# The decay of a selective scan kept in its PSUM bank instead of an SBUF ring

## The chip, the cores and the metric

The kernel runs on one core of one Trainium2 chip. The metric is the device time of one execution in microseconds (us), from the first to the last instruction. Lower is better.

## What is computed

The input is x of 4 sequences x 1024 tokens x 128 features, in float32. Two blocks follow each other, each behind a layer norm and with a residual.

The first is a state-space mixer with 8 heads. For each head, 32 inner channels and 16 states:

```python
xz = einsum('blhd,hde->blhe', layernorm(x) by heads, W_in)     # xin, z
xc = silu(causal conv of 4 taps over xin + conv_b)
dtr, Bm, Cm = split(einsum(xc, W_xp))
dt = softplus(dtr * W_dt + b_dt);  A = -exp(A_log)
h_t = exp(dt_t * A) * h_{t-1} + (dt_t * x_t) * B_t             # the scan over tokens
y_t = sum_n h_t * C_t
out = (y + Dp * xc) * silu(z) projected by W_out
```

The second is a mixture of 8 experts (128 to 256 to 128, relu) with a softmax over the two largest router logits. All experts are computed and weighted by their gates.

## The kernel before

The 4096 tokens are cut into 8 chunks of 512 tokens (`TOK`). The scan of a chunk runs over 32 channels (`DI`), one tile of 128 partitions (8 heads x 16 states) by 512 tokens per channel. So there are 256 channel tiles in all. For channel tile i of a chunk the engines do this:

- TensorE broadcasts dt from `stack` into the bank `ps_dt[i % 2]` and dt*x into the bank `ps_dx[i % 2]` (`bcast`, L604 to L615; w is 0 for dt and 1 for dt*x). Below they are called dt(i) and dx(i).
- ScalarE takes exp(-A * dt) out of `ps_dt` into the SBUF ring `decay`, 8 tiles deep (`decays`, L442).
- VectorE multiplies `ps_dx` by B into `drive` (`drives`, L774) and runs the scan, `state <- decay, drive` (`scan`, L782).
- GpSimd multiplies the state by C into `prod` (`product`, L367).
- TensorE sums four products at a time into `ps_y` (`y_group`, L617).

The chunks are pipelined. In one step of the outer order, `step(ca, cb, cc, cd, par)`, chunk cb runs its 32 scans while the projections, convolution and softplus of the next chunk (ca, "stage a") and the output projection, norm, router and experts of the chunks before (cc and cd, "stage c") are worked in between. Nothing of this is scheduled at run time. Each engine has its own instruction list, written out slot by slot from tables: `PE_AT`, `ACT_AT`, `DVE_AT`, `POOL_AT`, `ROUTE_AT`, `HIDDEN_AT` and so on give the slot i (for VectorE the half slot j = 2i or 2i + 1) at which a piece of side work stands. Each engine executes its list in order and stops at a semaphore wait until it is met.

On VectorE the list of slot i is: `drives(i + 1)`, side work with even j, `scan(i)`, side work with odd j.

On TensorE the list of slot i is, with `LOOK` = 3: dt(i + 3), dx(i + 1), a `y_group` in every fourth slot, then the side work of the slot. In `bcast` the matmul dt(n) waits for `s_de >= n - 1`, which is the exp of tile n - 2, and dx(n) waits for `s_dr >= n - 1`, the drive of tile n - 2. These are the tiles that had the same bank.

Of the kernel before, what the change touches and what calls it, by code (L numbers as in the profile page):

```python
# [29 lines left out]
ACT = mybir.ActivationFunctionType  # L30
AX_X = mybir.AxisListType.X

P = 128
# [3 lines left out]
DI = NT * NS * NQ  # L37
# [4 lines left out]
TOK = 512  # L42
# [3 lines left out]
EPS = 1e-5  # L46
XP = 1 + 2 * N
RING = 8
LOOK = 3
BIG = 3.0e38  # L50


# [2 lines left out]

PE_AT = dict(turn=4, in0=5, in1=6, in2=7, in3=8, dtr=9, dt0=10, dt1=11, b=16, c=25, y=3, out=5,
             turn2=8, route=9)


ACT_AT = dict(norm=3, xnT=4, xin0=5, xin1=6, z0=7, z1=9, silu=9, dtr=9, sp00=10, sp01=12, sp02=12,
              sp03=14, sp10=14, sp11=15, sp12=16, sp13=23, b=22, c=28, pc00=15, pc01=15, pc02=21,
              pc03=21, pc10=25, pc11=26, pc12=29, pc13=30, norm2=7, turn2=9, expo=15)

DVE_AT = dict(stat0=1, stat1=2, stat2=2, pad=3, conv0=14, conv1=14, conv2=14, dt0=27, dt1=45,
              skip0=35, skip1=6, x2=11, cstat0=11, cstat1=12, cstat2=12)

POOL_AT = dict(rstd=0, mul0=13, mul1=23, re00=16, re01=18, re02=19, re03=20, re10=25, re11=25,
               re12=30, re13=31, rstd2=5, gate0=30, gate1=2)  # L70

ROUTE_AT = [17, 18, 19, 20, 21, 22, 23, 24, 25, 25, 27, 27, 28, 28, 29, 30, 31, 32]


HIDDEN_AT = [9, 11, 12, 14, 15, 17, 19, 20, 23, 25, 27, 28, 29, 31, 32, 35]
RELU_AT = [10, 11, 14, 15, 16, 18, 20, 22, 24, 27, 28, 29, 30, 33, 34, 35]
EXPERT_AT = [13, 14, 18, 18, 20, 21, 24, 24, 28, 29, 32, 32, 34, 34, 36, 36]
SCALE_AT = [18, 19, 22, 24, 30, 33, 34, 36]
ADD_AT = [38, 45, 51, 52, 60, 67, 73, 74]

HIDDEN_LAST = [11, 13, 15, 16, 17, 18, 19, 19, 21, 22, 23, 25, 27, 29, 30, 30]
RELU_LAST = [11, 13, 16, 16, 17, 18, 18, 20, 22, 24, 25, 25, 27, 27, 27, 29]
EXPERT_LAST = [15, 16, 18, 18, 19, 21, 23, 23, 25, 25, 28, 29, 30, 30, 30, 31]
SCALE_LAST = [17, 18, 23, 24, 26, 27, 30, 31]
ADD_LAST = [36, 39, 47, 57, 57, 60, 63, 63]

Y_AT = 6

# [16 lines left out]
def channel(i):  # L105

    return i // DT, i % DT // NS, i % NS


def build(nc, x, consts, chan, w_in, w_dt, a_log, w_r, b_r, w_1, b_1, w_2, b_2, out):  # L110
# [3 lines left out]
    with ctx:  # L114
        def sb(name, shape, dt=F32):
            return ctx.enter_context(nc.sbuf_tensor(name, shape, dt))

        def sem(name):
            return ctx.enter_context(nc.semaphore(name))
# [43 lines left out]
        pieces = sb("pieces", [P, NT, 3, 2, TOK], BF16)  # L163
        stack = sb("stack", [96, 2, NT, NS, 2, TOK], BF16)

        decay = sb("decay", [P, RING, TOK])
        drive = sb("drive", [P, 4, TOK])
        state = sb("state", [P, RING, TOK])
        prod = sb("prod", [P, RING, TOK])
# [4 lines left out]
        x2 = sb("x2", [P, TT, P])  # L174
# [16 lines left out]
        expo = sb("expo", [P, TT, E])  # L191
# [8 lines left out]
        ps_dt = [ctx.enter_context(nc.psum_tensor(f"ps_dt{i}", [P, TOK], F32)) for i in range(2)]  # L200
# [44 lines left out]
        s_de = sem("decay_ready")  # L245
        s_dr = sem("drive_ready")
        s_h = sem("state_ready")
# [30 lines left out]
        def is_last(c, n):  # L278

            return isinstance(c, int) and c >= n_chunks - n  # L280
# [8 lines left out]
        def expert_slots(c):  # L289

            if is_last(c, 2):
                return HIDDEN_LAST, RELU_LAST, EXPERT_LAST, ADD_LAST, SCALE_LAST
            return HIDDEN_AT, RELU_AT, EXPERT_AT, ADD_AT, SCALE_AT

# [16 lines left out]
        def nonneg(eng, s, value):  # L311

            if isinstance(value, int) and value <= 0:
                return
            eng.wait_ge(s, value)
# [121 lines left out]
        def _(act):  # L437
# [4 lines left out]
            def decays(c, i):  # L442
                n = DI * c + i
                T, q, s = channel(i)
                d = DT * T + NQ * s + q
                if isinstance(c, int) and c == 0 and i == 0:
                    act.wait_ge(s_aneg, 1)
                act.wait_ge(s_bdt, n + 1)
                nonneg(act, s_h, n - RING + 1)
                act.activation(decay[:, n_mod(i), :], ps_dt[i % 2][:, :], ACT.Exp,  # L450
                               scale=neg_a[:, d:d + 1]).then_inc(s_de, 1)

            def a_copy(dst, job, c, done):
# [71 lines left out]
            def step(ca, cb, cc, cd, par):  # L525
# [5 lines left out]
                for i in range(DI):  # L531
                    if cb is not None and i + LOOK - 1 < DI:
                        decays(cb, i + LOOK - 1)
                    if ca is not None and i + LOOK - 1 >= DI:
                        decays(ca, i + LOOK - 1 - DI)
                    if cd is not None:
# [62 lines left out]
        def _(pe):  # L599
# [4 lines left out]
            def bcast(c, i, w, par):  # L604

                n = DI * c + i
                T, q, s = channel(i)
                if w == 0:
                    nonneg(pe, s_de, n - 1)
                    bank, done = ps_dt[i % 2], s_bdt  # L610
                else:
                    nonneg(pe, s_dr, n - 1)
                    bank, done = ps_dx[i % 2], s_bdx
                pe.matmul(bank[:, :], sel[:, q, :], stack[:, par, T, s, w, :],  # L614
                          start=True, stop=True).then_inc(done, 1)  # L615
# [12 lines left out]
            def project(weights, rhs):  # L628
                for j, (a, b) in enumerate(zip(weights, rhs)):
                    mm = pe.matmul(ps_a[:, :], a, b, start=(j == 0), stop=(j == len(weights) - 1))  # L630
                mm.then_inc(s_ta, 1)

            def stage_a(c, i, par):
                xcs = [xc[:, par, T, :] for T in range(NT)]
                if i == PE_AT["turn"]:
                    nonneg(pe, s_bc, 2 * c)
# [3 lines left out]
                    mm.then_inc(s_ta, 1)  # L640
                if i == PE_AT["in0"]:
                    pe.wait_ge(s_xnT, c + 1)
                    project([win2[:, 0, :]], [xnT[:, :]])
                if i == PE_AT["in1"]:
                    pe.wait_ge(s_cva, 2 * c + 1)
                    project([win2[:, 1, :]], [xnT[:, :]])
                if i == PE_AT["in2"]:
                    pe.wait_ge(s_cva, 2 * c + 2)
                    project([win2[:, 2, :]], [xnT[:, :]])
                if i == PE_AT["in3"]:  # L650
                    pe.wait_ge(s_z, 2 * c + 1)
                    project([win2[:, 3, :]], [xnT[:, :]])
                if i == PE_AT["dtr"]:

# [85 lines left out]
            def step(ca, cb, cc, cd, par):  # L740
                bpar = 1 - par
                for i in range(DI):
                    if cb is not None:
                        if i + LOOK == DT:
                            pe.wait_ge(s_sk[1], 16 * 12 * (cb + 1))
                        if i + LOOK < DI:
                            bcast(cb, i + LOOK, 0, bpar)
                        if i + 1 < DI:
                            bcast(cb, i + 1, 1, bpar)
                        if i >= Y_AT and (i - Y_AT) % NS == 0:  # L750
                            y_group(cb, (i - Y_AT) // NS)
                    if ca is not None and i + LOOK >= DI:

                        if i + LOOK == DI:
                            pe.wait_ge(s_sk[0], 16 * 12 * (ca + 1))
                        bcast(ca, i + LOOK - DI, 0, par)
                        if i == DI - 1:
                            bcast(ca, 0, 1, par)
                    if cd is not None:
                        stage_c(cd, DI + i)  # L760
                    if cc is not None:
                        stage_c(cc, i)
                    if ca is not None:
                        stage_a(ca, i, par)
# [8 lines left out]
        def _(dve):  # L773
# [8 lines left out]
            def scan(c, i, par):  # L782

                n = DI * c + i
                dve.wait_ge(s_de, n + 1)
                dve.wait_ge(s_dr, n + 1)
                if i % NS == 0 and (i >= RING) == (par == 0):

                    nonneg(dve, s_pr, n - RING + NS + 1)
                else:  # L790
                    nonneg(dve, s_pr, n - RING + 1)
                initial = 0.0
                if par == 1:
                    if i % NS == 0:

                        dve.wait_ge(s_ca, carries(c, i))
                    initial = carry[:, i:i + 1]
                dve.tensor_tensor_scan(state[:, n_mod(i), :], decay[:, n_mod(i), :], drive[:, i % 4, :],  # L798
                                       initial, ALU.mult, ALU.add).then_inc(s_h, 1)

            def carries(c, i):

                return half(c, NR) + i // NS + 1
# [154 lines left out]
            def stage_c(c, j, par):  # L958
# [15 lines left out]
                for k in range(R_STEPS):  # L974
                    if j == ROUTE_AT[k]:
                        routing(c, k)
# [67 lines left out]
def n_mod(i):  # L1044

    return i % RING
# [53 lines left out]
```

## Time and profile before

| what | value |
|---|---|
| time before, median of 3 runs | 894.07 us (891.41 to 896.19) |
| span of the profiled execution | 898.4 us |
| first and last scan of the profiled execution | 50.7 us, and 835.6 us |
| scans | 256, with the channel tiles of 8 chunks |

The span is the profiled execution's own time; no other figure is given for it. It is 0.5% above the median. The scans fill the middle of it. In the first 50.7 us the first chunk is prepared, and in the last 61.4 us only the experts of the last chunk are left.

### The profile page before, as it was taken

The page shows a single profiled execution, that of the slowest core. Times are in us where ns is not written, and L with a number is a line of the kernel's source. Part 1 is how long each engine was busy: PE and PEld are TensorE (multiplying, and loading weights), DVE is VectorE, ACT ScalarE, POOL GpSimd, SP SyncE. Part 2 cuts the span into 40 slices and gives each one's busy share as a digit, 9 for nine tenths or more (in the row PEclk, how much of TensorE's full clock was granted, in tenths as well). Part 3 has the DMA queues.
Part 4 walks back from the last instruction along what each step waited for, and adds up shares of the span by engine and source line. Part 5 has one row for each costly group of instructions (what it writes and reads, how often), then busy time and mean ns, then how long its engine had stood idle before and what let it go on. Part 6 is the DMA issues. An engine that isn't in the chain of part 4 may idle for free. (4 is left out here: it accounts for less than half of the span.)

```text
span 898.4 us, 10738 instructions
## 1 busy us (share of the span) xinstructions
PE 683.0 (76%) x2832; PEld 319.1 (36%) x2832; DVE 787.9 (88%) x1003; ACT 493.1 (55%) x978; POOL 615.8 (69%) x420
## 2 busy tenths in 40 slices
PE   3666645877889787877779778787868866788497
PEld 1111102333453434333433335243433424244355
DVE  3079989999998999999998999899999999899521
ACT  3656422855567644955467554674557553354245
POOL 0375998558975889469965899458985799545400
PEclk9967575998879988998888998698989998799779
DMA  4120110001100110001100010001110110000000
GB/s 135 29 65 1 24 35 24 12 13 35 36 24 13 24 36 24 13 13 35 38 24 8 20 43 12 23 12 30 29 36 0 25 36 14 23 0 1 13 0 13
DMA packets 24558, 22.27 MB, mean 25 GB/s; under 512 B 4254, under 2 KB 17718, under 8 KB 24502
## 3 DMA queue, kind: packets, MB, share of 16 engines
q1 hardware_dynamic: 20806, 19.83, 8.7%
q10 hardware_dynamic: 3696, 1.84, 0.7%
q8 instruction: 17, 0.28, 0.1%
q14 instruction: 39, 0.32, 0.1%
HBM read 6.97 MB, written 2.10 MB: 10 GB/s over the span
## 5 line engine op out<-in xcount | busy, mean ns | idle before, releaser
L375 POOL TENSOR_TENSOR prod<-state,bc 128x512 f32<-128x512 f32 x256 | 394.3, 1548 | 174.3 <-DVE state L798 173.9
L798 DVE TENSOR_TENSOR_SCAN state<-decay,carry,drive 128x512 f32<-128x512 f32 x128 | 214.2, 1674 | 0.0
L798 DVE TENSOR_TENSOR_SCAN state<-decay,drive 128x512 f32<-128x512 f32 x128 | 210.8, 1647 | 0.0
L450 ACT ACTIVATE decay<-ps_dt,neg_a 128x512 f32<-128x512 f32 x256 | 172.2, 687 | 52.0 <-PE ps_dt L614 42.8
L779 DVE TENSOR_TENSOR drive<-ps_dx,bc 128x512 f32<-128x512 f32 x256 | 171.1, 668 | 25.3 <-PE ps_dx L614 22.8
L614 PE MATMUL ps_dx<-stack,sel 96*128 96x512 bf16 x256 | 110.5, 432 | 67.6 <-DVE drive L779 66.7
L681 PE MATMUL ps_c<-xn2T,w 128*128 128x512 f32 x224 | 130.0, 664 | 21.4 <-ACT hid L493 21.4
L700 PE MATMUL ps_c<-w,hid 128*128 128x128 f32 x896 | 129.0, 297 | 0.0
L700 PEld LDWEIGHTS ps_c<-w,hid 128*128 128x128 f32 x896 | 117.7, 206 | 21.0 <-issue 17.7
L614 PE MATMUL ps_dt<-stack,sel 96*128 96x512 bf16 x256 | 109.6, 434 | 4.8 <-DMA stack<-pieces 2.4
L624 PE MATMUL ps_y<-prod,cst 128*32 128x512 f32 x512 | 77.8, 683 | 36.1 <-POOL prod L375 35.9
L493 ACT ACTIVATE hid<-ps_c,b 128x512 f32<-128x512 f32 x112 | 77.0, 688 | 41.0 <-PE ps_c L681 40.4
L614 PEld LDWEIGHTS ps_dx<-stack,sel 96*128 96x128 bf16 x256 | 26.6, 104 | 146.8 <-DVE drive L779 119.4
L614 PEld LDWEIGHTS ps_dt<-stack,sel 96*128 96x128 bf16 x256 | 26.2, 105 | 104.2 <-issue 64.6
L412 POOL TENSOR_TENSOR val<-val,pieces 128x512 f32<-128x512 f32 x32 | 55.7, 1751 | 0.2
L681 PEld LDWEIGHTS ps_c<-xn2T,w 128*128 128x128 f32 x224 | 41.7, 209 | 39.9 <-ACT hid L493 27.6
L503 ACT ACTIVATE xn<-ps_c,gates 128x128 f32<-128x128 f32 x112 | 31.9, 368 | 43.5 <-PE ps_c L700 37.3
L419 POOL TENSOR_TENSOR pieces<-val,pieces 128x512 bf16<-128x512 f32 x32 | 53.0, 1658 | 1.6 <-ACT pieces L594 1.6
L630 PE MATMUL ps_a<-xnT,win 128*128 128x512 f32 x64 | 44.6, 786 | 10.9 <-ACT cv L468 9.2
L926 DVE TENSOR_TENSOR acc<-xn,acc 128x512 f32<-128x512 f32 x32 | 39.5, 1234 | 10.2 <-ACT xn L503 10.1
L503 ACT ACTIVATE scaled<-ps_c,gates 128x128 f32<-128x128 f32 x112 | 31.9, 372 | 29.2 <-PE ps_c L700 17.1
L404 POOL TENSOR_TENSOR val<-val,xc 128x512 f32<-128x512 f32 x16 | 24.0, 1499 | 34.1 <-DVE val L838 34.1
(111 smaller groups left out, 844.8 us busy)
## 6 DMA issues: line engine op xcount, KB each, us to landing
stack<-pieces SPq DMA_DIRECT2D x192, 64.0 KB, 2.0
xres<-x_in SPq DMA_DIRECT2D x8, 256.0 KB, 2.9
block_out<-acc SPq DMA_DIRECT2D x8, 256.0 KB, 2.3
xt<-x_in ACTq DMA_DIRECT2D x7, 256.0 KB, 3.2
w<-w_in SPq DMA_DIRECT2D x1, 1024.0 KB
cst<-consts_in SPq DMA_DIRECT2D x1, 409.5 KB, 3.3
xt<-x_in SPq DMA_DIRECT2D x1, 256.0 KB, 2.8
wdt_b<-w_dt_in SPq DMA_DIRECT2D x1, 128.0 KB, 3.2
```

The lines of the kernel that those rows point to most:

```text
L375: pool.tensor_tensor(prod[:, n_mod(i), :], state[:, n_mod(i), :], bc[:, par, 1, :], ALU.mult).then_inc(s_pr, 1)
L412: pool.tensor_tensor(val[:, w, T, :], val[:, w, T, :], pieces[:, T, 0, w, :], ALU.subtract).then_inc(s_re, 1)
L419: pool.tensor_tensor(pieces[:, T, 2, w, :], val[:, w, T, :], pieces[:, T, 1, w, :], ALU.subtract).then_inc(s_re, 1)
L450: act.activation(decay[:, n_mod(i), :], ps_dt[i % 2][:, :], ACT.Exp, scale=neg_a[:, d:d + 1]).then_inc(s_de, 1)
L493: act.activation(hid[:, e % 2, half, :], hidden_bank(c, half)[:, :], ACT.Relu, bias=b1[:, 2 * e + half:2 * e + half + 1]).then_inc(s_re1, 1)
L503: op = act.activation(scaled[e % 2][:, t, :], out_bank(c, e)[:, t * P:(t + 1) * P], ACT.Copy, scale=gates[:, t, e:e + 1])
L614: pe.matmul(bank[:, :], sel[:, q, :], stack[:, par, T, s, w, :], start=True, stop=True).then_inc(done, 1)
L624: mm = pe.matmul(ps_y[32 * s:32 * s + 32, :], ysel[:, q, :], prod[:, n_mod(NS * g + s), :], start=(q == 0), stop=(q == NQ - 1))
L681: pe.matmul(hidden_bank(c, half)[:, :], w1[:, e, half * P:(half + 1) * P], xn2T[:, :], start=True, stop=True).then_inc(s_l1, 1)
L700: mm = pe.matmul(bank[:, t * P:(t + 1) * P], hid[:, e % 2, half, t * P:(t + 1) * P], w2[:, e, half, :], start=False, stop=(t == TT - 1 and ...
L779: dve.tensor_tensor(drive[:, i % 4, :], ps_dx[i % 2][:, :], bc[:, par, 0, :], ALU.mult).then_inc(s_dr, 1)
L798: dve.tensor_tensor_scan(state[:, n_mod(i), :], decay[:, n_mod(i), :], drive[:, i % 4, :], initial, ALU.mult, ALU.add).then_inc(s_h, 1)
```

## The change

ScalarE writes the exp back into the bank that it reads, `ps_dt[i % 2]`. The scan reads its decay there. The SBUF ring `decay` is gone, and so is ScalarE's wait for a free place of the ring. A bank may be written by the next broadcast only when the scan has read it, so dt(n) now waits for `s_h >= n - 1`, which is the scan of tile n - 2, in place of its exp. `LOOK` goes from 3 to 2, so TensorE's slot i has dt(i + 2), and it now stands behind dx(i + 1) instead of ahead of it. Some tables put side work one to five slots later.

```diff
-LOOK = 3
+LOOK = 2
...
-PE_AT = dict(turn=4, in0=5, in1=6, in2=7, in3=8, dtr=9, dt0=10, dt1=11, b=16, c=25, y=3, out=5,
-             turn2=8, route=9)
+PE_AT = dict(turn=4, in0=5, in1=6, in2=7, in3=8, dtr=9, dt0=10, dt1=11, b=16, c=25, y=3, out=6,
+             turn2=9, route=10)
...
-              pc03=21, pc10=25, pc11=26, pc12=29, pc13=30, norm2=7, turn2=9, expo=15)
+              pc03=21, pc10=25, pc11=26, pc12=29, pc13=30, norm2=8, turn2=10, expo=17)
...
-              skip0=35, skip1=6, x2=11, cstat0=11, cstat1=12, cstat2=12)
+              skip0=39, skip1=9, x2=13, cstat0=13, cstat1=14, cstat2=14)
...
-               re12=30, re13=31, rstd2=5, gate0=30, gate1=2)
+               re12=30, re13=31, rstd2=6, gate0=30, gate1=4)
...
-ROUTE_AT = [17, 18, 19, 20, 21, 22, 23, 24, 25, 25, 27, 27, 28, 28, 29, 30, 31, 32]
+ROUTE_AT = [22, 23, 24, 25, 26, 27, 28, 29, 30, 30, 32, 32, 33, 33, 34, 35, 36, 37]
...
-HIDDEN_AT = [9, 11, 12, 14, 15, 17, 19, 20, 23, 25, 27, 28, 29, 31, 32, 35]
+HIDDEN_AT = [10, 11, 12, 14, 15, 17, 19, 20, 23, 25, 27, 28, 29, 31, 32, 35]
...
-        decay = sb("decay", [P, RING, TOK])
...
-                nonneg(act, s_h, n - RING + 1)
-                act.activation(decay[:, n_mod(i), :], ps_dt[i % 2][:, :], ACT.Exp,
+                act.activation(ps_dt[i % 2][:, :], ps_dt[i % 2][:, :], ACT.Exp,
                                scale=neg_a[:, d:d + 1]).then_inc(s_de, 1)
...
                 if w == 0:
-                    nonneg(pe, s_de, n - 1)
+                    nonneg(pe, s_h, n - 1)
                     bank, done = ps_dt[i % 2], s_bdt
...
+                        if i + 1 < DI:
+                            bcast(cb, i + 1, 1, bpar)
                         if i + LOOK < DI:
                             bcast(cb, i + LOOK, 0, bpar)
-                        if i + 1 < DI:
-                            bcast(cb, i + 1, 1, bpar)
...
-                        bcast(ca, i + LOOK - DI, 0, par)
                         if i == DI - 1:
                             bcast(ca, 0, 1, par)
+                        bcast(ca, i + LOOK - DI, 0, par)
...
-                dve.tensor_tensor_scan(state[:, n_mod(i), :], decay[:, n_mod(i), :], drive[:, i % 4, :],
+                dve.tensor_tensor_scan(state[:, n_mod(i), :], ps_dt[i % 2][:, :], drive[:, i % 4, :],
                                        initial, ALU.mult, ALU.add).then_inc(s_h, 1)
```

`RELU_AT`, `SCALE_AT`, `ADD_AT` and the `_LAST` tables of the last two chunks move by up to four (half) slots in the same way. VectorE's order of drives and scans is as it was.

## Rows read from the trace of the kernel before

**Rows 1.** The windows view: core and stretch in us, busy time of each engine, granted clock.

```profile
core 0: us, PE busy (x) PEld busy (x) DVE busy (x) ACT busy (x) POOL busy (x), PEclk, DMA share, GB/s
50.70:837.00 786.30, 612.63 (x2591) 284.03 (x2589) 761.08 (x926) 444.03 (x878) 596.14 (x399) 0.86 0.09 22
...
50.70:141.75 91.05, 53.44 (x150) 12.19 (x148) 85.03 (x94) 42.03 (x70) 76.89 (x51) 0.67 0.10 25
...
338.80:439.70 100.90, 78.45 (x353) 38.45 (x350) 100.29 (x123) 59.46 (x120) 76.66 (x50) 0.92 0.10 25
...
837.00:898.40 61.40, 44.37 (x208) 28.04 (x207) 14.88 (x40) 22.86 (x58) 6.70 (x6) 0.80 0.03 9
```

**Rows 2.** The page's costliest groups: busy us, mean ns of one, idle before it.

```profile
L375 POOL TENSOR_TENSOR prod<-state,bc 128x512 f32<-128x512 f32 x256 | 394.3, 1548 | 174.3 <-DVE state L798 173.9
L798 DVE TENSOR_TENSOR_SCAN state<-decay,carry,drive 128x512 f32<-128x512 f32 x128 | 214.2, 1674 | 0.0
L798 DVE TENSOR_TENSOR_SCAN state<-decay,drive 128x512 f32<-128x512 f32 x128 | 210.8, 1647 | 0.0
L450 ACT ACTIVATE decay<-ps_dt,neg_a 128x512 f32<-128x512 f32 x256 | 172.2, 687 | 52.0 <-PE ps_dt L614 42.8
L779 DVE TENSOR_TENSOR drive<-ps_dx,bc 128x512 f32<-128x512 f32 x256 | 171.1, 668 | 25.3 <-PE ps_dx L614 22.8
```

**Rows 3.** One line's view, of the scans and of the products: min/median/max ns.

```profile
L798 DVE TENSOR_TENSOR_SCAN state<-decay,drive x128: 1202/1641/2297, 50.7 to 743.8; 128x512 f32<-128x512 f32 x128
L375 POOL TENSOR_TENSOR prod<-state,bc x256: 1256/1272/2252, 52.0 to 839.5; 128x512 f32<-128x512 f32 x128
```

**Rows 4.** The timeline around 402 us: start, duration in us, instruction, idle before it.

```profile
402.01 1.60 POOL L412 TENSOR_TENSOR val<-val,pieces 128x512 f32<-128x512 f32 x1
...
402.53 2.17 DVE L798 TENSOR_TENSOR_SCAN state<-decay,carry,drive 128x512 f32<-128x512 f32 x1
...
404.62 0.66 DVE L779 TENSOR_TENSOR drive<-ps_dx,bc 128x512 f32<-128x512 f32 x1
...
404.78 1.27 POOL L375 TENSOR_TENSOR prod<-state,bc 128x512 f32<-128x512 f32 x1 [1.16 <-DVE state L798]
...
405.33 0.39 PE L614 MATMUL ps_dx<-stack,sel 96*128 96x512 bf16 x1 [2.38 <-DVE drive L779]
```

**Rows 5.** The timeline near the first scans, where VectorE waits for a broadcast.

```profile
48.12 0.44 PE L614 MATMUL ps_dx<-stack,sel 96*128 96x512 bf16 x1
...
48.67 0.69 DVE L779 TENSOR_TENSOR drive<-ps_dx,bc 128x512 f32<-128x512 f32 x1 [6.57 <-PE ps_dx L614]
...
55.03 0.69 DVE L779 TENSOR_TENSOR drive<-ps_dx,bc 128x512 f32<-128x512 f32 x1
55.64 1.22 DVE L798 TENSOR_TENSOR_SCAN state<-decay,drive 128x512 f32<-128x512 f32 x1
```

**Rows 6.** TensorE's timeline in a dense stretch of chunk 3.

```profile
380.37 1.16 PE L700 MATMUL ps_c<-w,hid 128*128 128x128 f32 x8
381.36 0.38 PE L614 MATMUL ps_dt<-stack,sel 96*128 96x512 bf16 x1
381.58 0.38 PE L614 MATMUL ps_dx<-stack,sel 96*128 96x512 bf16 x1
381.89 1.06 PE L624 MATMUL ps_y<-prod,cst 128*32 128x512 f32 x8
382.89 1.13 PE L681 MATMUL ps_c<-xn2T,w 128*128 128x512 f32 x2
383.85 1.05 PE L700 MATMUL ps_c<-w,hid 128*128 128x128 f32 x8
384.74 0.38 PE L614 MATMUL ps_dt<-stack,sel 96*128 96x512 bf16 x1
```

**Rows 7.** TensorE's timeline, in chunk 0, behind two gaps.

```profile
83.17 0.61 PE L614 MATMUL ps_dx<-stack,sel 96*128 96x512 bf16 x1 [1.54 <-DVE drive L779]
...
131.95 1.94 PE L624 MATMUL ps_y<-prod,cst 128*32 128x512 f32 x8 [6.28 <-POOL prod L375]
```

**Rows 8.** The waits: us in total, times, longest.

```profile
PE ps_dx L614 <- DVE drive L779: 66.7, 50, 3.5
...
DVE drive L779 <- PE ps_dx L614: 22.8, 14, 6.6
```

More of the change, by code:

```diff
@@ L76 @@
-RELU_AT = [10, 11, 14, 15, 16, 18, 20, 22, 24, 27, 28, 29, 30, 33, 34, 35]
+               re12=30, re13=31, rstd2=6, gate0=30, gate1=4)
+ROUTE_AT = [22, 23, 24, 25, 26, 27, 28, 29, 30, 30, 32, 32, 33, 33, 34, 35, 36, 37]
+HIDDEN_AT = [10, 11, 12, 14, 15, 17, 19, 20, 23, 25, 27, 28, 29, 31, 32, 35]
+RELU_AT = [11, 12, 14, 15, 16, 18, 20, 22, 24, 27, 28, 29, 30, 33, 34, 35]
 EXPERT_AT = [13, 14, 18, 18, 20, 21, 24, 24, 28, 29, 32, 32, 34, 34, 36, 36]
-SCALE_AT = [18, 19, 22, 24, 30, 33, 34, 36]
@@ L79 @@
[L79 to L85, printed above, removed]
+SCALE_AT = [19, 20, 22, 24, 30, 33, 34, 36]
+ADD_AT = [40, 45, 51, 52, 60, 67, 73, 74]
+HIDDEN_LAST = [13, 15, 17, 18, 19, 20, 21, 21, 23, 24, 25, 27, 29, 31, 32, 32]
@@ L87 @@
+RELU_LAST = [13, 15, 18, 18, 19, 20, 20, 22, 24, 26, 27, 27, 29, 29, 29, 31]
+EXPERT_LAST = [17, 18, 20, 20, 21, 23, 25, 25, 27, 27, 30, 31, 32, 32, 32, 33]
+SCALE_LAST = [19, 20, 25, 26, 28, 29, 32, 33]
+ADD_LAST = [40, 43, 51, 61, 61, 64, 67, 67]
 Y_AT = 6
```

## The prediction

> **What bounds the kernel now.** I read the windows first, to see where the time lies. The scans fill 786.3 of 898.4 us, and VectorE is busy for 761.1 of these; TensorE has 612.6 and GpSimd 596.1 [rows 1]. In a full chunk VectorE is busy for 100.3 of 100.9 us. So VectorE sets the pace, and TensorE is ahead of it: broadcasts wait 66.7 us for drives, drives only 22.8 us for broadcasts [rows 8].
>
> Then I read what VectorE is busy with. The groups show scans of 1.65 and 1.67 us [rows 2], but the shortest takes 1.20 us [rows 3]. The timeline shows why [rows 4]. A GpSimd instruction runs from 402.01 to 403.61. The scan issued at 402.53 ends at 404.70, which is 1.09 us behind GpSimd's end. A scan that is not held takes 1.22 [rows 5]. So scans and GpSimd's instructions exclude each other: the scan's row holds up to 1 us of waiting. (The Trainium skill, "SBUF — State Buffer", section "Who interferes with whom", states this: a VectorE instruction with two inputs in SBUF and a GpSimd instruction that reads SBUF block each other, and one with a single SBUF input does not contend. The trace agrees for the two-input form with the 2.17 us row; the one-input form, the drive, shows 0.66 to 0.69 throughout.)
>
> **What the change gives.** The scan keeps one SBUF tensor input, drive. If its row falls to the unheld 1.22 us, the 425.0 us of scans [rows 2] become 256 x 1.22 = 312, a gain of 113 us of VectorE time. The bounds are 0 (the wait stays, or reading PSUM costs as much) and 425 - 256 x 1.20 = 118. I take 113, as the drive reads PSUM at a steady 0.67 us [rows 2]. ScalarE's exp changes only its target. By the 0.69 us rows I count it as unchanged; it is hidden, because its result is needed one whole slot later. The dropped ring wait costs nothing either way: ScalarE has 444 us of work in 786 [rows 1].
>
> **What the change takes.** The step that decides is the new wait in TensorE's list. Slot i is now: dx(i+1), dt(i+2), y_group, side work. dt(i+2) waits for scan(i). Behind it on TensorE's queue stand all side work of slot i and then dx(i+2), the first of slot i+1. VectorE, after scan(i) and the odd side work, wants drive(i+2), which needs dx(i+2). So in each slot:
>
> scan(i) ends -> dt(i+2) -> TensorE's side work of slot i -> dx(i+2) -> drive(i+2) -> scan(i+1) ends.
>
> The two engines take turns. TensorE stands still while VectorE does drive and scan, and VectorE stands still while TensorE does its slot. Before, dt waited for an exp two tiles back and dx for a drive two tiles back, so TensorE could be almost two slots ahead. Swapping dx ahead of dt doesn't help, since the dx that VectorE wants next is that of the next slot. (The Trainium skill, "PSUM — Partial Sum Buffer", section "Engine vs sequencer instructions", has matmuls start and complete in program order. That speaks against the change here: nothing behind the waiting dt may pass it. The trace agrees: TensorE was idle for 2.38 us until the waiting dx of 405.33 us could start [rows 4].)
>
> The length of a turn, VectorE's part: drive start to scan start 0.61, scan 1.22 [rows 5]; end of a VectorE instruction to the matmul that it releases 0.05 (405.28 to 405.33) [rows 4]; end of dx to drive start up to 0.11 [rows 5], taken as 0.07. Sum 1.95, times 256 = 499 us.
>
> VectorE's other work: its 761 us less 425 and 171 [rows 2] are 165 us. What stands at odd half slots lies beside TensorE's turn. What stands at even ones (the six convolution steps at 14, half of the adds and half of the routing) lies between drive and scan, where nothing covers it. Bounds 0 and 165; half of it is 83, which I take. For slots whose odd work or whose wait on ScalarE outlasts TensorE's turn I add 20 us (bounds 0 and 60, the latter about 8 us a chunk).
>
> TensorE's part is its whole work in this stretch, since every piece stands in one of the turns: 612.6 us at a granted clock of 0.86, which is 612.6 x 0.86 = 527 us at full clock [rows 1]. It is now cut into 256 pieces, and at the end of each dx VectorE waits for the whole 0.38 us row, where a matmul followed by another costs 0.22 (381.36 to 381.58) [rows 6]. That is up to 256 x 0.16 = 41 us more; the busy time holds part of it already, so I add 20: 547 us at full clock. As a check from single rows: a slot with a hidden-layer matmul has 0.22 + 0.96 + 0.38 = 1.56 us on TensorE [rows 6], so its turn takes 3.5 us where nothing else stands in it, and a slot with a y_group and an expert's two halves about 3 us more. The mean turn at full clock is 1.95 + 547/256 + 0.40 = 4.5 us, against 786.3/256 = 3.07 us before. VectorE's gain is inside this: the turn has the unheld scan.
>
> **The clock.** TensorE runs at 1.2 or 2.4 GHz, and the granted clock is the mean of a stretch: a broadcast row is 0.38 us at the higher and 0.61 us at the lower, a y_group 1.06 and 1.94 [rows 6, 7]. In chunk 0, where TensorE had many gaps, the granted clock was 0.67; in the full chunk 0.92 [rows 1]. A gap of 1.54 us had a low-clock broadcast right behind it, with a short burst before the gap [rows 7]. With the change every slot has a gap of about 1.9 us. That is nearer to chunk 0 than to chunk 3, but chunk 0 had gaps up to 6.28 us [rows 7], and no gap of this kind is left. I take 0.74, between 0.67 and the 0.86 of the whole. TensorE's part is then 547 / 0.74 = 739 us; at 0.86 it is 636, at 0.67 816.
>
> **Sum.** Before the first scan 50.7 us and after 837 us 61.4 us, together 112; these keep their order but for small shifts. 112 + 499 + 83 + 20 + 739 = 1453 us. I say 1450. The sum is against a span of 898.4; the median is 894.07, 0.5% lower, which I leave out, as the clock is worth far more.
>
> **The rivals.**
>
> 1. The clock holds. Same turns, but TensorE is granted 0.86 or more, as before: 112 + 499 + 83 + 20 + 636 = 1350 us, at a full clock all through 1261. For it speaks that after a gap of 2.38 us a broadcast took 0.39 us [rows 4]; against it the 0.67 of chunk 0 [rows 1].
>
> 2. The clock stays low or waits come on top. At 0.62 TensorE's part is 882 and the time 1596 us. It needs more low clock than chunk 0 had, or ScalarE's blocks (silu, softplus, expert scaling) to delay matmuls, which then delay VectorE with no lead to absorb it.
>
> 3. The other side: the port relief decides. If the dt wait did not hold back dx, for instance because TensorE's turn fell beside VectorE's work, VectorE would still set the pace with 761 - 113 = 648 us, plus 112 = 760 us. TensorE's 613 us would fit under it. The 2.17 us row [rows 4] speaks for it. (By the rule of the Trainium skill, "SBUF — State Buffer", section "Who interferes with whom", taken alone, this is how the time would come out.) It decides only if a turn of TensorE costs VectorE less than 113/256 = 0.44 us per tile. But dt and dx alone take 0.22 + 0.38 = 0.60 us with no side work at all. So the loss is larger than the gain even in the emptiest slot, unless my reading of the queue is wrong.
>
> 4. The change does not do what it says: the scans stay at 1.65 us, because something other than the second SBUF input holds them. With the turns as above this adds up to 113 us to the forecast, to 1560; without the turns the time stays at 894.
>
> **How the numbers follow.** Turns with a clock or waits in between, 1385 to 1590 us, likeliest 1450: 0.62. Rival 1, 1250 to 1385: 0.22. Rival 2, above 1590: 0.06. Turns that cost much less than I worked out, 900 to 1250: 0.02. Rival 3, faster: 0.07. No change: 0.01. Rival 4 with turns lies inside the first range. A range from 1280 to 1590 leaves out rivals 2 and 3, the cheap turns and a small part of rival 1, together 0.18. A measurement of this kernel can tell 0.5% from no change; faster by more than that 0.07, within it 0.01, slower 0.92.
>
> **What the changed kernel's profile would show.** The unheld scan: rows of about 1.22 us, with VectorE busy for some 650 us of a much longer span. The turns: the wait of drives for ps_dx as the largest of all, several hundred us in about 250 cases, where it was 22.8 in 14; dt matmuls waiting for the scan, not the exp; a scan-to-scan distance never under 2.5 us. The clock: granted clock 0.70 to 0.78 between first and last scan. The even side work: slot 7, with six convolution steps between drive and scan, the longest for VectorE. It would be wrong if drives wait for dx in few cases (rival 3), or if the clock column stays at 0.86 (rival 1).

## The result

The changed kernel takes 1566.4 us (median of 4 runs, 1565.1 to 1567.4), and the kernel before takes 894.4 us (4 runs) beside it. The ratio is 1.751, with a 95% interval of 1.747 to 1.754. The change makes the kernel 75% slower. The forecast was 1450 us, with a range of 1280 to 1590. The runs of a kernel can fall into a fast and a slow state, and ratios are of fast runs alone.

**The windows** of the changed kernel show the same stretches as [rows 1]: all scans (48.2 to 1504.8 us), the first chunk, a full chunk, and what follows the scans.

```profile
core 0: us, PE busy (x) PEld busy (x) DVE busy (x) ACT busy (x) POOL busy (x), PEclk, DMA share, GB/s
48.20:1504.80 1456.60, 898.81 (x2572) 373.21 (x2573) 601.61 (x925) 454.61 (x876) 455.82 (x400) 0.61 0.05 12
48.20:183.90 135.70, 64.67 (x148) 13.54 (x148) 70.95 (x94) 41.64 (x68) 54.66 (x53) 0.54 0.08 20
754.70:945.90 191.20, 121.44 (x354) 52.52 (x354) 75.15 (x123) 62.49 (x122) 59.82 (x56) 0.62 0.05 13
1504.80:1563.80 59.00, 44.03 (x231) 28.93 (x229) 13.73 (x41) 24.64 (x63) 4.10 (x4) 0.91 0.03 10
```

VectorE was busy for less time than before (602 us against 761) in 1457 us instead of 786. A full chunk takes 191 us and VectorE is busy for 75 of them, where it was busy for 100.3 of 100.9. TensorE is busy for 899 us instead of 613, at a granted clock of 0.61 instead of 0.86. Its work in full-clock time is nearly the same: 899 x 0.61 = 548 us, against 613 x 0.86 = 527.

**The groups** answer to [rows 2]: busy us, mean ns of one, idle before it and what ended it.

```profile
L374 POOL TENSOR_TENSOR prod<-state,bc 128x512 f32<-128x512 f32 x256 | 332.3, 1298 | 868.6 <-DVE state L796 868.6
L777 DVE TENSOR_TENSOR drive<-ps_dx,bc 128x512 f32<-128x512 f32 x256 | 176.9, 691 | 787.6 <-PE ps_dx L612 779.2
L612 PE MATMUL ps_dt<-stack,sel 96*128 96x512 bf16 x256 | 142.5, 556 | 560.5 <-DVE state L796 558.0
L448 ACT ACTIVATE ps_dt<-ps_dt,neg_a 128x512 f32<-128x512 f32 x256 | 169.2, 661 | 528.1 <-PE ps_dt L612 528.1
...
L796 DVE TENSOR_TENSOR_SCAN state<-ps_dt,carry,drive 128x512 f32<-128x512 f32 x128 | 163.1, 1274 | 3.3 <-ACT ps_dt L448 3.3
L796 DVE TENSOR_TENSOR_SCAN state<-ps_dt,drive 128x512 f32<-128x512 f32 x128 | 155.3, 1213 | 0.0
```

The scans fell from 425.0 to 318.4 us. The product fell too, from 1.55 to 1.30 us. The trace shows that the two now seldom meet: 25 of the 256 scans start while a GpSimd instruction runs, where it was 213. Against this gain stand 779 us in which drives wait for the dx matmul, and 558 us in which the dt matmul waits for a scan. Each engine waits for the other.

**The waits** answer to [rows 8]: us in total, times, longest.

```profile
DVE drive L777 <- PE ps_dx L612: 779.2, 240, 9.4
...
PE ps_dt L612 <- DVE state L796: 558.0, 253, 7.3
```

Before, drives waited in 14 cases; now it is 240 of 256. **The timeline** shows one turn without side work, in the first chunk:

```profile
167.71 1.21 DVE L796 TENSOR_TENSOR_SCAN state<-ps_dt,drive 128x512 f32<-128x512 f32 x1
168.97 0.10 PEld L612 LDWEIGHTS ps_dt<-stack,sel 96*128 96x128 bf16 x1 [2.82 <-DVE state L796]
168.97 0.61 PE L612 MATMUL ps_dt<-stack,sel 96*128 96x512 bf16 x1 [1.92 <-DVE state L796]
...
169.37 0.63 PE L612 MATMUL ps_dx<-stack,sel 96*128 96x512 bf16 x1
...
170.04 0.69 DVE L777 TENSOR_TENSOR drive<-ps_dx,bc 128x512 f32<-128x512 f32 x1 [1.13 <-PE ps_dx L612]
...
170.65 1.21 DVE L796 TENSOR_TENSOR_SCAN state<-ps_dt,drive 128x512 f32<-128x512 f32 x1
```

The first scan ends at 168.92 and dt starts at 168.97. Then dx is done at 170.00, the drive starts at 170.04 and the next scan at 170.65. The turn takes 2.94 us, with the matmuls at the lower clock (0.61 and 0.63). The next fence shows a turn with one projection between dt and dx, which takes 4.65 us (808.21 to 812.86):

```profile
809.48 0.61 PE L612 MATMUL ps_dt<-stack,sel 96*128 96x512 bf16 x1 [1.92 <-DVE state L796]
...
809.88 1.91 PE L628 MATMUL ps_a<-xnT,win 128*128 128x512 f32 x2
...
811.58 0.63 PE L612 MATMUL ps_dx<-stack,sel 96*128 96x512 bf16 x1
...
812.25 0.69 DVE L777 TENSOR_TENSOR drive<-ps_dx,bc 128x512 f32<-128x512 f32 x1 [2.84 <-PE ps_dx L612]
```

### The profile page after: what moved, and what is told of

Its sections match the earlier page's. It is cut to its first block and busy times, and to the rows that moved or that the text cites. A ratio compares the mean times of both kernels' runs of the same rounds, so it can differ in the third digit from the quotient of the medians.

```text
span 1563.8 us, 10494 instructions
## 1 busy us (share of the span) xinstructions
PE 966.9 (62%) x2832; PEld 408.7 (26%) x2832; DVE 627.2 (40%) x1003; ACT 504.0 (32%) x978; POOL 472.9 (30%) x420
## 5 line engine op out<-in xcount | busy, mean ns | idle before, releaser
L374 POOL TENSOR_TENSOR prod<-state,bc 128x512 f32<-128x512 f32 x256 | 332.3, 1298 | 868.6 <-DVE state L796 868.6
L777 DVE TENSOR_TENSOR drive<-ps_dx,bc 128x512 f32<-128x512 f32 x256 | 176.9, 691 | 787.6 <-PE ps_dx L612 779.2
L612 PE MATMUL ps_dt<-stack,sel 96*128 96x512 bf16 x256 | 142.5, 556 | 560.5 <-DVE state L796 558.0
L448 ACT ACTIVATE ps_dt<-ps_dt,neg_a 128x512 f32<-128x512 f32 x256 | 169.2, 661 | 528.1 <-PE ps_dt L612 528.1
L679 PE MATMUL ps_c<-xn2T,w 128*128 128x512 f32 x224 | 193.0, 960 | 0.0
L698 PE MATMUL ps_c<-w,hid 128*128 128x128 f32 x896 | 187.9, 387 | 0.0
L698 PEld LDWEIGHTS ps_c<-w,hid 128*128 128x128 f32 x896 | 173.9, 290 | 33.4 <-issue 32.7
L796 DVE TENSOR_TENSOR_SCAN state<-ps_dt,carry,drive 128x512 f32<-128x512 f32 x128 | 163.1, 1274 | 3.3 <-ACT ps_dt L448 3.3
L796 DVE TENSOR_TENSOR_SCAN state<-ps_dt,drive 128x512 f32<-128x512 f32 x128 | 155.3, 1213 | 0.0
L622 PE MATMUL ps_y<-prod,cst 128*32 128x512 f32 x512 | 113.6, 977 | 0.0
L628 PE MATMUL ps_a<-xc,wbc 128*128 128x512 f32 x64 | 52.1, 962 | 1.7 <-ACT bc L453 1.0
```

What stands on the lines that cost most here:

```text
L374: pool.tensor_tensor(prod[:, n_mod(i), :], state[:, n_mod(i), :], bc[:, par, 1, :], ALU.mult).then_inc(s_pr, 1)
L448: act.activation(ps_dt[i % 2][:, :], ps_dt[i % 2][:, :], ACT.Exp, scale=neg_a[:, d:d + 1]).then_inc(s_de, 1)
L622: mm = pe.matmul(ps_y[32 * s:32 * s + 32, :], ysel[:, q, :], prod[:, n_mod(NS * g + s), :], start=(q == 0), stop=(q == NQ - 1))
L679: pe.matmul(hidden_bank(c, half)[:, :], w1[:, e, half * P:(half + 1) * P], xn2T[:, :], start=True, stop=True).then_inc(s_l1, 1)
L698: mm = pe.matmul(bank[:, t * P:(t + 1) * P], hid[:, e % 2, half, t * P:(t + 1) * P], w2[:, e, half, :], start=False, stop=(t == TT - 1 and ...
L777: dve.tensor_tensor(drive[:, i % 4, :], ps_dx[i % 2][:, :], bc[:, par, 0, :], ALU.mult).then_inc(s_dr, 1)
```

## The experiments

Twelve kernels were run. The theory was that the wait of dt for the scan makes the two engines take turns, and that the low clock which the turns bring lengthens TensorE's part. The rivals were the PSUM bank itself, the order and the shifted tables.

### Which of the edits costs it

**The ring put back, the wait kept (e5).** ScalarE writes `decay` again and the scan reads it there. dt still waits for the scan.

```diff
-                act.activation(ps_dt[i % 2][:, :], ps_dt[i % 2][:, :], ACT.Exp,
+                nonneg(act, s_h, n - RING + 1)
+                act.activation(decay[:, n_mod(i), :], ps_dt[i % 2][:, :], ACT.Exp,
...
-                dve.tensor_tensor_scan(state[:, n_mod(i), :], ps_dt[i % 2][:, :], drive[:, i % 4, :],
+                dve.tensor_tensor_scan(state[:, n_mod(i), :], decay[:, n_mod(i), :], drive[:, i % 4, :],
```

> The changed kernel with the SBUF ring of decays put back, order and waits of the change kept (dt still waits for the scan). Theory (turns): the time is that of the changed kernel, since GpSimd's product has mostly ended before the next scan starts: 1570 to 1620 us, scans of 1.22 us in most slots. Rival (reading or writing the PSUM bank is itself a cost): clearly below 1550 us. Rival (the port relief hides a large part of the loss): above 1650 us.

Measured: 1586.0 us (2 runs), ratio to the kernel before 1.772 (1.766 to 1.778). In this order the bank itself is worth 20 us, and as a gain. The median scan is unheld even with two SBUF inputs, because in most turns GpSimd's product ends before the next scan starts. All scans together take 332.8 us, so of the 107 us by which they fell in the changed kernel, the turns bring 92 and the bank 14. The product takes 1.30 us here too. This is the line's view (min/median/max ns):

```profile
L798 DVE TENSOR_TENSOR_SCAN state<-decay,drive x128: 1193/1215/2248, 48.6 to 1346.7; 128x512 f32<-128x512 f32 x128
```

**The wait alone (e9).** As e5, but dt waits for the exp again, as in the kernel before.

```diff
                 if w == 0:
-                    nonneg(pe, s_h, n - 1)
+                    nonneg(pe, s_de, n - 1)
```

> Everything of the change but the bank: order, LOOK = 2 and tables of the change, the SBUF ring put back, and dt waiting for the exp two tiles back again, as before the change. Against the ring form that waits for the scan (1586 us) it differs in this wait alone. Theory (the wait makes the turns): 890 to 940 us, drives wait for ps_dx below 50 us in total. Rival (the order, the smaller LOOK or the shifted tables cost too): above 1000 us.

Measured: 959.4 us (4 runs), ratio 1.068 (1.059 to 1.077). The one line that separates it from e5 is worth 627 us. The waits of drives show it. They are 103 us here, where I had expected less than 50, against 785 in e5:

```profile
DVE drive L779 <- PE ps_dx L614: 103.4, 32, 6.5
```

But 959 lay above the 890 to 940 that I expected, so something else in the change costs 65 us.

**The tables alone (e12).** The kernel before with the tables of the change (`PE_AT` to `ADD_LAST`), and nothing else.

> The kernel before with the tables of the change and nothing else. The form with order, LOOK and tables of the change and the old wait took 959 us, 65 us over the kernel before, where my theory had 0 to 45. If the shifted tables cost this, about 950 us here. If the smaller LOOK and the order of dx and dt cost it, 890 to 905 us here.

Measured: 964.8 us (4 runs), ratio 1.079 (1.075 to 1.083). So the tables alone cost 70 us in the old kernel, and `LOOK` and the order of dx and dt cost nothing that shows (965 with the tables alone, 959 with all three). One place of it can be seen: the first matmul of an expert (L695) waits for the scaled output of the expert before. The tables moved the routing steps and the first scaling (slot 18 to 19) later, and left the second expert at slot 18. First TensorE's idle time before the matmuls of L695 in the kernel before (us, times), then with the tables:

```profile
  ACT scaled L503: 2.3, 7
```

```profile
  ACT scaled L503: 43.4, 8
```

So TensorE stands 41 us more at this place, about 5 us a chunk. How much of this reaches the time was not measured, and which table entries make up the 70 us was not taken apart.

### Which part of the turn costs what

**dt behind the side work (e1).** Slot i becomes dx(i+1), y_group, side work, dt(i+2). Four entries in three tables move by one slot, since the side work may now wait only for ScalarE's entries of the same slot or an earlier one.

```diff
 # in each slot of TensorE's list
-                        if i + LOOK < DI:
-                            bcast(cb, i + LOOK, 0, bpar)
...
                     if ca is not None:
                         stage_a(ca, i, par)
+                    if cb is not None:
+                        if i + LOOK < DI:
+                            bcast(cb, i + LOOK, 0, bpar)
```

> The changed kernel with one move: in each slot of TensorE's list dt(i+2) stands behind the side work, not ahead of it; the dx stays one slot ahead (three table entries move by one slot). Theory (turns): the side work now lies beside VectorE's drive and scan, but dt and dx (0.60 us and more) still stand between a scan and the next drive. 112 + 499 + 83 + 20 + 256 x 0.7 = 893 us, and some 10 us a chunk for slots whose side work is longer than VectorE's 1.8 us: about 970 us, between 900 and 1100. Rival (the wait of dt is not what costs; the exp in the bank, the PSUM read or the shifted tables do): stays above 1450 us.

Measured: 1136.0 us at a clock of 0.77; a second run took 1157.6. Moving the side work out of the turn gives 430 us back. It is slower than the 970 expected and outside the 900 to 1100. Drives still wait 344.7 us for dx, in 210 cases. That a side work longer than one drive and scan holds up the next pair would explain it, but was not tested.

**dx two ahead (e2), and both (e3).** In e2 slot i is dx(i+2), dt(i+2), side work. In e3 it is dx(i+2), side work, dt(i+2), with the four entries of e1 moved too. The reload of `stack` waits for dt as well.

```diff
-                        if i + 1 < DI:
-                            bcast(cb, i + 1, 1, bpar)
+                        if i + LOOK < DI:
+                            bcast(cb, i + LOOK, 1, bpar)
```

> The changed kernel with dx also two slots ahead: slot i has dx(i+2), dt(i+2), then the side work. Theory (turns): VectorE finds its next dx in the bank when a scan ends, so dt, dx and most side work leave its path. VectorE's own list is 112 + 256 x 1.75 + 83 = 643 us, plus slots whose side work is longer than one drive and scan, 100 to 200 us: about 830 us, between 760 and 900, and faster than the kernel before if below 890. Drives wait for ps_dx less than 200 us in total, where it is 779 us. Rival (not the order but the PSUM bank costs): above 1450 us.

> Both moves: slot i has dx(i+2), side work, dt(i+2). Theory (turns): the side work of a slot has the longest time beside VectorE, since dt(i+2) is needed only for scan(i+2). About 780 us, between 720 and 860, not slower than the form with dt ahead of the side work. Rival: a late dt makes the exp late, so that scans wait for ScalarE and it is slower than that form. If the PSUM bank itself costs: above 1450 us.

Measured: e2 1045.0 us, ratio 1.171 (1.168 to 1.175). e3 1017.0 us, ratio 1.139 (1.134 to 1.144). The drives' waits fell as the theory said, in e2 and e3:

```profile
DVE drive L776 <- PE ps_dx L613: 168.2, 93, 5.3
```

```profile
DVE drive L778 <- PE ps_dx L613: 132.1, 69, 5.1
DVE val L837 <- ACT soft L486: 77.6, 16, 12.3
```

So most of the turns are gone, but both forms missed my numbers by some 200 us and are slower than the kernel before. By the waits in its list TensorE is at most one slot ahead, where it was almost two, and its granted clock is still 0.81. Both forms also keep the shifted tables. The side work chains (softplus, routing, expert scaling) now stop VectorE one after another. The timeline of e3 shows how such a stretch begins: the convolution steps hold the scan, TensorE stands for 5 us, and the matmuls behind it run at the lower clock.

```profile
403.95 0.61 PE L613 MATMUL ps_dt<-stack,sel 96*128 96x512 bf16 x1 [5.05 <-DVE state L797]
404.35 0.63 PE L613 MATMUL ps_dx<-stack,sel 96*128 96x512 bf16 x1
...
404.77 1.91 PE L629 MATMUL ps_a<-xnT,win 128*128 128x512 f32 x2
```

**e3 with the ring (e6).** The edit of e5 on e3.

> The form with dx two ahead and dt behind the side work (1017 us), with the SBUF ring of decays put back and all waits kept. This measures what the PSUM read is worth where VectorE is nearly free of turns. Theory: scans are held by GpSimd again, mean above 1.5 us, up to 113 us more VectorE time; part of it lies in waits for TensorE, so 1060 to 1120 us. If the PSUM read is worth nothing: 1017 us, and scans stay at 1.22 us.

Measured: 1059.9 us, ratio 1.185 (1.181 to 1.190), against 1.139 for e3. Reading the decay from PSUM is worth 43 us here. The scans' rows are 404 us in e6 and 318 in e3, so 86 us. Half of this does not reach the time: drives wait 94 us for dx in e6, and 132 in e3. The groups of e6:

```profile
L799 DVE TENSOR_TENSOR_SCAN state<-decay,drive 128x512 f32<-128x512 f32 x128 | 203.2, 1588 | 0.1
L799 DVE TENSOR_TENSOR_SCAN state<-decay,carry,drive 128x512 f32<-128x512 f32 x128 | 200.9, 1570 | 2.3 <-ACT decay L451 2.3
```

**e3 with two places mended (e7), and with added matmuls (e8).**

```diff
-DVE_AT: conv0=14, conv1=14, conv2=14, dt0=27
+DVE_AT: conv0=15, conv1=16, conv2=17, dt0=31      # and what follows dt0, one to two slots later
...
+                for _ in range(2 if w == 1 else 0):      # e8 alone
+                    pe.matmul(bank[:, :], sel[:, q, :], stack[:, par, T, s, w, :], start=True, stop=True)
```

> The form with dx two ahead and dt behind the side work (1017 us), with the six convolution steps spread over half slots 15, 16 and 17 (they all stand at 14 between a drive and a scan, 4 us) and the first softplus and what follows it two slots later (VectorE waits 6.6 us for it in a chunk). If these fixed places cost what the trace shows, 4 to 8 us a chunk go: 960 to 1000 us. If the wait only moves to the next piece of the chain: within 1% of 1017 us.

> The same with each dx matmul executed three times into its bank, the signal on the last: 512 added matmuls that only keep TensorE at work (0.22 us each at the higher clock, 113 us in all). If the low clock is what makes slots 8 to 18 slow there, the granted clock rises from 0.81 towards 0.9 and the time falls below that of the form without them, to 900 to 960 us. If TensorE's own length is the limit, the time rises by 30 to 110 us.

Measured: e7 1000.3 us, ratio 1.117 (1.113 to 1.121), so 17 us are gained, at the upper edge of the 960 to 1000 that I expected. e8 985.4 us, ratio 1.103 (1.099 to 1.107): with 512 matmuls more, the kernel is 15 us faster, and the granted clock is 0.89 instead of 0.81. The direction is as expected, and the size is smaller than the 900 to 960 that I gave.

### The clock

**Seven and three matmuls in the gap (e4, e11).** The changed kernel, with matmuls into the free `ps_dx` bank while TensorE would wait for the scan.

```diff
+            def fill(cb, i):
+                pe.wait_ge(s_dr, DI * cb + i + 1)
+                for _ in range(FILL):               # 7 in e4, 3 in e11
+                    pe.matmul(ps_dx[i % 2][:, :], sel[:, 0, :], sel[:, :, :].rearrange("p q m -> p (q m)"),
+                              start=True, stop=True)
...
                         if i + 1 < DI:
                             bcast(cb, i + 1, 1, bpar)
+                        if i < DI - 1:
+                            fill(cb, i)
```

> The changed kernel with seven added matmuls a slot (96x512 bf16, into a ps_dx bank that is free, read by nobody) in the time in which TensorE would wait for the scan. The order of the turns is unchanged. If the low clock (0.63) is a large term, as the sum has it, the granted clock rises to 0.9 or more and the time falls to the sum at full clock, 1261 us, at most 1330, though there is more work. If the clock is not a cause, the time is 1566 us or more, since seven matmuls at 0.22 to 0.43 us lie partly in the turn.

> The changed kernel with three added matmuls a slot in the gap where e4 had seven (1283 us at a granted clock of 0.95). If the clock follows how much of the gap is filled, it lies between 0.63 and 0.95 and the time between 1300 and 1550 us, near 1400. If three are not enough to raise it at all: 1566 us or a little more.

Measured: e4 1283.3 us, ratio 1.436 (1.432 to 1.440); e11 1386.8 us, ratio 1.551 (1.539 to 1.563). With 1785 added matmuls, and their wait for the drive that frees the bank, the kernel is 283 us faster. The group of the added matmuls in e4, its wait of drives, and its window over the scans:

```profile
L619 PE MATMUL ps_dx<-sel 96*128 96x512 bf16 x1785 | 446.2, 392 | 0.0
...
DVE drive L788 <- PE ps_dx L613: 512.5, 221, 7.2
```

```profile
48.00:1230.00 1182.00, 985.23 (x4389) 438.10 (x4387) 607.91 (x929) 457.48 (x886) 458.61 (x402) 0.95 0.06 15
```

The granted clock is 0.95 over the scans, where it was 0.61. In e11 the whole execution had 0.80. The order of the turns is that of the changed kernel, but drives wait 512.5 us instead of 779.2. So the low clock of 0.61, against 0.95, costs the changed kernel at least 283 us. This is not a share of the 672 us that the change costs, because the kernel before had 0.86 and not 0.95.

### The other operand

**The drive in its bank (e10).** The port relief needs one of the scan's two inputs out of SBUF, and this need not be the decay. Here, on the kernel before, the drive is written in place into `ps_dx`, and the decay stays in the ring. VectorE's list is turned round, so that dx(i+1), which now waits for scan(i-1), has drive(i) and scan(i) to lie beside.

```diff
                 if w == 0:
                     nonneg(pe, s_de, n - 1)
...
-                    nonneg(pe, s_dr, n - 1)
+                    nonneg(pe, s_h, n - 1)
...
-                nonneg(dve, s_h, n - 3)
-                dve.tensor_tensor(drive[:, i % 4, :], ps_dx[i % 2][:, :], bc[:, par, 0, :],
+                dve.tensor_tensor(ps_dx[i % 2][:, :], ps_dx[i % 2][:, :], bc[:, par, 0, :],
...
-                        if j % 2 == 0 and i + 1 < DI:
-                            drives(cb, i + 1, bpar)
                         if j % 2 == 1:
                             scan(cb, i, bpar)
+                        if j % 2 == 1 and i + 1 < DI:
+                            drives(cb, i + 1, bpar)
```

The scan reads `ps_dx[i % 2]` for the drive, and four small statistics entries and the first drive of the next chunk move by one half slot.

> The kernel before with the other input of the scan moved: the drive is written in place into its ps_dx bank and the scan reads the decay from the SBUF ring and the drive from PSUM. VectorE's list is turned to scan(i), drive(i+1), so that dx(i+1), which now waits for scan(i-1), has a drive and a scan to lie beside; dt and exp keep their lead. If one SBUF input is what frees the scan, scans take 1.2 us here too. TensorE's lead over VectorE is one slot, as in the forms with dx two ahead, so 950 to 1010 us; if the late exp was the larger part of their loss, 850 to 890 us and faster than before.

Measured: 858.6 us (856.6 to 860.0, 4 runs), ratio 0.960 (0.956 to 0.963). This beats both kernels. Unlike in e2 and e3, its dt and exp keep their lead, it has the old tables, which are worth 70 us in the old kernel, and VectorE's list is turned round. The one-slot lead of dx is common to them. So that lead alone was not what made e2 and e3 slow; the differences were not separated. The turned list with the drive in SBUF was not run either, so the 4% belong to the bank and the order together. Its groups, the scans' views (min/median/max ns) and its waits:

```profile
L777 DVE TENSOR_TENSOR ps_dx<-ps_dx,bc 128x512 f32<-128x512 f32 x256 | 172.7, 675 | 19.2 <-PE ps_dx L613 19.0
L796 DVE TENSOR_TENSOR_SCAN state<-decay,carry,ps_dx 128x512 f32<-128x512 f32 x128 | 163.4, 1277 | 9.1 <-issue 2.0 <-ACT decay L449 1.9 <-DVE ps_dx L777 0.6
L796 DVE TENSOR_TENSOR_SCAN state<-decay,ps_dx 128x512 f32<-128x512 f32 x128 | 155.8, 1217 | 8.7 <-issue 1.6 <-DVE ps_dx L777 1.1
```

```profile
L796 DVE TENSOR_TENSOR_SCAN state<-decay,ps_dx x128: 1201/1220/1222, 49.9 to 703.4; 128x512 f32<-128x512 f32 x128
L796 DVE TENSOR_TENSOR_SCAN state<-decay,carry,ps_dx x128: 1266/1280/1282, 133.7 to 798.0; 128x512 f32<-128x512 f32 x128
```

```profile
DVE lg L877 <- PE ps_c L727: 27.3, 8, 7.4
DVE acc L924 <- ACT scaled L502: 22.4, 10, 4.8
```

The scans are as short as in the changed kernel (319 us), and drives wait 19 us for dx instead of 779. Here scans and GpSimd's instructions do meet: 155 of the 256 scans start while one runs, and none takes over 1.28 us. Of the 106 us saved on scans, 36 arrive in the time.

## Why the prediction was right, and where its sum was off

**The mechanism held.** dt waits for the scan, dx stands behind dt, and VectorE needs this dx next. 240 of 256 drives wait, for 779 us. e5 and e9 differ only in this wait, by 627 us. e1 to e3 take the parts of the turn out and give 430 to 550 us back.

**The scan.** The prediction had 312 us of unheld scans and a gain of 113. It is 318 and 107. The size is right, but mostly for another reason than the one input fewer. In the changed kernel the turns keep scans and GpSimd apart, and e5, with two SBUF inputs, has 332.8 us. So 92 us of the gain come with the turns and 14 with the bank, and that the number fits is in part luck. The gain by the input itself shows where the two engines do meet. In e3 153 of 256 scans start under a GpSimd instruction and in e10 155, and all take 1.19 to 1.28 us, with the decay in PSUM in e3 and the drive in e10; with both in SBUF (e6) the mean is 1.58. This is the view of e3's scans:

```profile
L797 DVE TENSOR_TENSOR_SCAN state<-ps_dt,drive x128: 1191/1211/1224, 49.0 to 857.2; 128x512 f32<-128x512 f32 x128
L797 DVE TENSOR_TENSOR_SCAN state<-ps_dt,carry,drive x128: 1245/1272/1283, 139.7 to 955.0; 128x512 f32<-128x512 f32 x128
```

(The rule of the Trainium skill, "SBUF — State Buffer", section "Who interferes with whom", is that a VectorE instruction with at most one SBUF input, outside the two-port modes, does not contend with GpSimd. The scans of e3 and e10 agree, with at most 1.28 us.)

**The clock was mis-sized.** This is the term that makes the 116 us between 1450 and 1566. I took 0.74, between chunk 0 and the whole kernel before, and argued that gaps of 1.9 us are milder than the gaps up to 6.28 of chunk 0. Measured is 0.61, below chunk 0's 0.67. TensorE's part was 739 us in the sum and is 899. Its full-clock work was 547 in the sum and is 548. The step that failed is "no gap of this kind is left", said of chunk 0's gaps up to 6.28 us, from which I took a better clock than chunk 0's. Such gaps are left: the longest wait of a dt matmul is 7.3 us, and 11 gaps between the scans are over 3 us. And they are not needed for the low clock. The stretch below, most of a chunk, has 31 gaps over 1 us, 1.92 us in a plain turn, and none over 2.65:

```profile
805.00:991.00 186.00, 123.03 (x354) 54.09 (x353) 68.45 (x105) 60.72 (x120) 57.76 (x53) 0.60 0.05 11
```

Its granted clock is 0.60. Filling the gaps raises the clock (e11 and e4). Whether their number, length or spacing decides was not separated. At 0.61, the sum would have read 112 + 499 + 83 + 20 + 897 = 1611, outside the range. That 1566 lies inside it is owed to the next error, which goes the other way.

**The rest was too high by 49 us.** TensorE stood for 1456.6 - 898.8 = 558 us between the first and last scan, where the sum had 499 + 83 + 20 = 602; the time outside the scans is 107 instead of 112. Together: 1453 + 160 - 44 - 5 = 1564, the profiled span. The plain gap is 1.92 us, as against 1.95. So 256 x 1.92 = 492 are turns, which leaves 66 instead of 103 for VectorE's other work and the waits beside it. This other work was 165 us in the sum and is 602 - 318 - 177 = 106. Its rows fell as the scans' did: `acc<-xn,acc`, an expert's sum, takes 0.68 us instead of 1.23.

**The tables were left out.** I took the shifts as free. e12 shows 70 us for them in the kernel before. In the changed kernel they may cost less: the matmuls behind the scaled output (L693 there) wait 1.2 us for it, once. The change without its tables was not run.

**The rivals.** Rival 1 (the clock holds, 1350 us) did not happen, but e4 made it happen on purpose: 1283 us at 0.95, with added work. Rival 2 gave the clock right: at 0.62 it had 1596 us and named less clock than chunk 0's as its condition, which is what came. The time stayed below it by the rest that was too high. Rival 3 (the port relief decides) failed in the place that the prediction named: the turn costs far more than 0.44 us a tile. It does decide once the turn is gone and the exp keeps its lead (e10). Rival 4 (something other than the second SBUF input holds the scans) can't be excluded by the changed kernel's rows, since the turns shorten scans too. e10, and e3 against e6, exclude it.

**Signs.** No scan follows another in under 2.52 us (2.5 was the bound), and scan 7, behind the six convolution steps, has the longest distance in every chunk, such as 13.2 us at 803.55. The dt matmuls wait for the scan, in 253 cases. One sign missed, the clock: 0.61 where 0.70 to 0.78 stood. VectorE's busy time was also lower than the 650 us: 602 over the scans and 627 in all. 5.08 us of the 13.2 are a wait that I had not listed, of the residual add for the output projection:

```profile
796.62 0.69 DVE L963 TENSOR_TENSOR x<-ps_c,xres 128x512 f32<-128x512 f32 x1 [5.08 <-PE ps_c L711]
...
799.57 4.06 DVE L829 SCALAR_TENSOR_TENSOR cv<-xin,chn,cv 128x512 f32<-128x512 f32 x6
803.55 1.22 DVE L796 TENSOR_TENSOR_SCAN state<-ps_dt,drive 128x512 f32<-128x512 f32 x1
```

## What to carry to other kernels

Before a buffer's release is moved from an early reader to a late one, follow the waiting instruction's queue: what stands behind it, and which engine wants that next. If the answer is the engine that it waits for, the two take turns, and their times add. When a change has a good reason (here one SBUF input fewer) and a bad cost, look for the same reason at another operand, where the release comes early enough. And when a part got shorter, check that the stated reason did it: here the turns shortened the scans too.

## What the runs showed of the hardware that was not expected

TensorE's granted clock was 0.61 with a gap of about 2 us in nearly every slot (253 in 256), and 0.60 in a stretch of 186 us without any gap over 2.65 us. Work that nobody needs, put into these gaps, raised it to 0.80 (three matmuls a slot) and 0.95 (seven), and made the kernel 180 and 283 us faster. Even where TensorE was busy for 73% of the span (e3), with a granted clock of 0.81, work of this kind helped: two repeats of each dx matmul, on top of e7, gained 15 us.

ScalarE's exp takes 0.66 us when it writes to PSUM in place and 0.69 us when it writes to the SBUF ring (before, e5 and e10), the same 512 columns.
